# Gated linear attention: state products by strips of two heads, other PSUM banks, stage borders reordered

**Trace summary.** One profiled execution on the slowest core, in us unless ns is written; L12 is line 12 of the kernel. 1 busy time (PEld: TensorE's weight loads), 2 busy tenths in 40 slices (PEclk: granted clock), 3 DMA queues, 4 the chain that ended last, 5 costly groups with the idle time before them and its releaser, 6 DMA issues.

```text
span 1608.9 us, 30608 instructions
## 1 busy us (share of the span) xinstructions
PE 1579.4 (98%) x12274; PEld 1276.0 (79%) x12274; DVE 852.1 (53%) x1320; ACT 570.7 (35%) x990; POOL 167.5 (10%) x190
## 2 busy tenths in 40 slices
PE   7999999999999999999999999999999999999998
PEld 5787887777777778777777788888888888888886
DVE  5555445466787977978887351331515142241513
ACT  4333334275564745646565421111111111111111
POOL 4771000100111101201020000000000000000000
PEclk9999999999999999999999999999999999999999
DMA  7544333100120201202122523030301203030200
GB/s 176 152 131 84 78 85 86 59 27 11 50 85 0 85 27 58 85 0 85 61 77 104 160 92 138 0 137 0 137 0 36 100 0 137 0 137 0 89 16 26
DMA packets 50699, 113.15 MB, mean 70 GB/s; under 512 B 13321, under 2 KB 24665, under 8 KB 42466
## 3 DMA queue, kind: packets, MB, share of 16 engines
q1 hardware_dynamic: 47906, 99.95, 19.5%
q10 hardware_dynamic: 1152, 8.39, 1.3%
q0 software_dynamic: 1600, 4.25, 0.9%
HBM read 78.98 MB, written 33.59 MB: 70 GB/s over the span
## 4 chain that ended last, share of the span: by engine, by line
PE 88%; DVE 6%; DMA 2%; ACT 2%; issue 1%; SPq 0%; DVEq 0%; ACTq 0%
PE m_ps L1545 9%; PE m_ps L1547 9%; PE m_ps L1546 9%; PE a_ps L160 7%; PE a_ps L162 7%; PE a_ps L161 7%; PE f_ps L160 5%; PE f_ps L162 5%; PE f_ps L161 5%; PE m_ps L1559 4%; PE m_ps L1560 4%; PE m_ps L1561 4%; PE a_att L1294 3%; PE a_ps L1413 2%; PE a_ps L1315 2%; DVE row L1807 1%
## 5 line engine op out<-in xcount | busy, mean ns | idle before, releaser
L1545 PE MATMUL m_ps<-m_xshi,m_w 128*128 128x512 f32 x680 | 266.3, 392 | 1.8 <-DVE m_w L1536 1.8
L1782 DVE TENSOR_TENSOR m_h<-m_ps,m_silu 128x512 f32<-128x512 f32 x85 | 58.7, 691 | 395.2 <-PE m_ps L1547 395.2
L1547 PE MATMUL m_ps<-m_xshi,m_w 128*128 128x512 f32 x680 | 264.7, 389 | 0.0
L1546 PE MATMUL m_ps<-m_xslo,m_w 128*128 128x512 f32 x680 | 264.6, 389 | 0.0
L1846 ACT ACTIVATE m_silu<-m_ps 128x512 f32<-128x512 f32 x85 | 50.8, 598 | 328.1 <-PE m_ps L1547 328.1
L1545 PEld LDWEIGHTS m_ps<-m_xshi,m_w 128*128 128x128 f32 x680 | 127.7, 188 | 28.4 <-issue 2.5
L1547 PEld LDWEIGHTS m_ps<-m_xshi,m_w 128*128 128x128 f32 x680 | 127.7, 188 | 26.8
L1546 PEld LDWEIGHTS m_ps<-m_xslo,m_w 128*128 128x128 f32 x680 | 127.7, 188 | 26.2 <-issue 0.2
L1110 POOL TENSOR_TENSOR row<-row,a_r 128x512 f32<-128x512 f32 x32 | 51.6, 1642 | 330.0 <-DMA a_r<-scratch_r 330.0
L1031 DVE TENSOR_TENSOR a_a<-a_att,causal 128x1024 f32<-128x1024 f32 x64 | 75.2, 1217 | 11.7 <-PE a_att L1294 11.7
L1855 ACT ACTIVATE m_h0hi<-m_h 128x512 fp32r<-128x512 f32 x46 | 29.1, 633 | 135.2 <-DVE m_h L1782 135.2
(11 more groups left out here) (311 smaller groups left out, 3495.2 us busy)
## 6 DMA issues: line engine op xcount, KB each, us to landing
row<-scratch_xn SPq DMA_DIRECT2D x16, 1024.0 KB, 4.9
row<-scratch_xmid SPq DMA_DIRECT2D x16, 1024.0 KB, 7.2
m_xt<-in_L_attn_W SPq DMA_DIRECT2D x33, 256.0 KB, 2.9
f_xt<-in_L_attn_x SPq DMA_DIRECT2D x32, 256.0 KB, 8.1
scratch_xn<-row SPq DMA_DIRECT2D x8, 1024.0 KB, 9.0
scratch_gate<-row ACTq DMA_DIRECT2D x8, 1024.0 KB, 3.9
scratch_xmid<-row SPq DMA_DIRECT2D x8, 1024.0 KB, 3.9
row<-scratch_gate SPq DMA_DIRECT2D x8, 1024.0 KB, 10.5
```

The costliest lines, as they stand in the source:

```text
L1545: pe.matmul(ps, wh, xh, start=k == 0, stop=False)
L1546: pe.matmul(ps, wh, xl, start=False, stop=False)
L1547: ins = pe.matmul(ps, wl, xh, start=False, stop=k == LAST)
L1782: dve.tensor_tensor(h[n], dense.region(f"b{j}"), silu[n], ALU.mult).then_inc(dense.taken_sem(f"b{j}"), 1)
```

**Starting point.**

- median of 3 runs: 1610.52 us (1609.8 to 1611.31)
- the profiled execution's own time: 1610.95 us
- its span: 1608.9 us
- PE (TensorE matmul) busy: 1579.4 us, 98%
- DVE (VectorE) busy: 852.1 us, 53%
- ACT (ScalarE) busy: 570.7 us, 35%
- POOL (GpSimd) busy: 167.5 us, 10%
- granted TensorE clock: 0.998 of full speed
- TensorE's share of the chain that ended last: 88%

**Reference program.**

```python
xn = layernorm(x)                                  # x: 8 rows of 512 tokens x 512
# attention, on xn: 16 heads, keys of 16, values of 32
xn1 = rmsnorm(xn, ln1_w)
q, k, v = xn1 @ Wq, xn1 @ Wk * 32 ** -0.5, xn1 @ Wv
gk = log_sigmoid(xn1 @ Wkg1 @ Wkg2 + bkg2) / 16
g = xn1 @ Wg + bg
def step(S, inp):                                  # over the tokens, a state 16 x 32 for each head
    qt, kt, vt, gt = inp
    S = S * exp(gt)[..., None] + kt[..., None] * vt[..., None, :]
    return S, einsum('bhk,bhkd->bhd', qt, S)
o = silu(g) * layernorm_of_each_head(o)
s = xn + o @ Wo
s = s + silu(rmsnorm(s, ln2_w) @ W1) * (rmsnorm(s, ln2_w) @ W3) @ W2
# gate, on xn: a router over 8 experts of rank 64
h = relu(xn @ fW1 + fb1)
alpha = softmax(h @ fW2 + fb2)
gate = silu(sum over k of alpha_k * U_k @ (V_k @ xn))
out = x + s * gate
```

**Modification.**

- The state holds two heads for each strip of 32 key rows (`[128, 2, 64]`), and is multiplied with the queries by tiles of 32 rows x 64 columns, four strips to a group, into two banks (`a_mix`, EVEN and ODD).
- The turned keys go to the second half of the ODD bank. In chunks 1 and 2 they are turned after the next row's part, and the state product waits for their copy by ScalarE.
- The ring of three banks is replaced by fixed places: two banks, and for the late results (`z`, `v1`, `v2`, `g0` to `g2`) the four banks of the attention weights.
- The inner gate `u` comes out of TensorE in four copies, is copied once by ScalarE, and VectorE subtracts in one of them.
- At the border of f and a VectorE no longer clears the attention banks, and TensorE waits for them after `v0`. Table loads move to the split of the row. At the border of a and m some weight loads come earlier and one result lies in another slot.
- GpSimd's preparation of the attention weights waits at each piece for the statistics of a later row of stage f.

```diff
@@ weights
-    w["wkg1"] = sb("wkg1", [P, KT, 32 + RANK], F32R)
+    w["wkg1"] = sb("wkg1", [P, KT, 4 * RANK], F32R)
@@ prepare_attention_weights
+    cost = {"wkg1": 0, "wk": 1, "wq": 1, "wv": 4, "wg": 2, "wo": 2}
+    done = list(itertools.accumulate(cost[name] for name, _, _ in jobs))
     for n, (name, src, kt) in enumerate(jobs):
+        w["statistics"](pool, 1 + max(done[n] - 1, 0) // 8)
         if n + 1 < len(jobs):
             load(n + 1)
@@ phase_a
-        state = [sb(f"state{n}", [P, GR, HG * VH]) for n in range(2)]
+        state = [sb(f"state{n}", [P, GR, 2 * VH]) for n in range(2)]
-        psum = [ctx.enter_context(nc.psum_tensor(f"a_ps{b}", [P, 512], F32))[:] for b in range(4)]
+        psum = [ctx.enter_context(nc.psum_tensor(f"a_ps{b}", [P, 512], F32))[:] for b in range(2)]
+        ps_mix = ctx.enter_context(nc.psum_tensor("a_mix", [P, 2, 512], F32))[:]
+        EVEN, ODD = 0, 1
+        places = {result: n for n, results in enumerate((
+            ["k0", "ds0", "var0", "q0", "ds2", "var2", "var3", "v3", "o0", "o2"],
+            ["k1", "u", "ds1", "var1", "q1", "ms", "v0", "g3", "o1", "o3"],
+            ["z0", "g0"], ["z1", "g1"], ["v1", "g2"], ["v2"])) for result in results}
+        turned = Regions(count, "kt", [ps_mix[:, ODD, GR * P:]], list(range(NC - 1)))
-        mix = Regions(count, "mix", psum[3:4], list(range(NC)))
+        mix = Regions(count, "mix", [ps_mix[:, :, 0:QD // 2 * P]], list(range(NC)))
+        def statistics(eng, i):
+            eng.wait_ge(*f.count.at("mv", i))
@@ VectorE
             def inner_gate(i, at=dense):
-                dve.wait_ge(*at.ready("u", i))
-                ps = at.region("u")[0:RANK]
-                dve.tensor_copy(u[0:RANK], ps).then_inc(count.sem("uhi"), 1)
-                dve.tensor_copy(u[64:64 + RANK], ps).then_inc(count.sem("uhi"), 1)
-                dve.tensor_copy(u[96:96 + RANK], at.region("u")[32:32 + RANK]).then_inc(count.sem("uhi"), 1)
+                low = slice(2 * RANK, 3 * RANK)
                 dve.wait_ge(*count.at("uhi", i))
-                dve.tensor_tensor(u[32:32 + RANK], ps, u[0:RANK].bitcast(F32), ALU.subtract).then_inc(at.taken_sem("u"), 1)
+                dve.tensor_tensor(u[low], at.region("u")[low], u[low].bitcast(F32), ALU.subtract).then_inc(at.taken_sem("u"), 1)
@@ VectorE, body
-                        for g in range(GR):
-                            ins = dve.tensor_tensor(new[:, g, :].rearrange("p (h o v) -> p h o v", o=2, v=VH),
-                                                    bcast(ds[:, g], 1, HG // 2),
-                                                    bcast(hmask.rearrange("p (h o) -> p h o", o=2), 3, VH), ALU.mult)
-                            if g == 0:
-                                ins.then_inc(count.sem("first"), 1)
-                        ins.then_inc(dense.taken_sem(f"ds{c}"), 1)
+                        dve.tensor_tensor(new.rearrange("p g (o v) -> p g o v", v=VH), ds,
+                                          bcast(bcast(parity, 1, GR), 3, VH), ALU.mult).then_inc(dense.taken_sem(f"ds{c}"), 1)
@@ ScalarE
+            def inner_gate(i, at=dense):
+                act.wait_ge(*at.ready("u", i))
+                act.activation(u[0:4 * RANK], at.region("u")[0:4 * RANK], ACT.Copy).then_inc(count.sem("uhi"), 1)
+            def keys(i, c):
+                act.wait_ge(*turned.ready(c, i))
+                act.activation(flat(kt_sb), turned.region(c), ACT.Copy).then_inc(turned.taken_sem(c), 1)
@@ ScalarE, body
-                    for part in (("k0", "k1"), ("c1",), ("q0",), ("q1",))[c]:
+                    if c == 1:
+                        squares(i, (2,))
+                    for part in (("k0", "k1"), ("u",), ("q0",), ("q1",))[c]:
                         ahead(part)
+                    if 0 < c < NC - 1:
+                        keys(i, c)
@@ TensorE, body
-                    if c + 1 < NC:
-
+                    if c == 0:
                         pe.wait_ge(*count.at("mkh", i))
-                        pe.wait_ge(*dense.free(f"kt{c}", i))
-                        ps = dense.region(f"kt{c}")
-                        for g in range(GR):
-                            ins = pe.transpose(ps[:, g * P:(g + 1) * P], khat[:, gcs[g], :], ident)
-                        ins.then_inc(dense.ready_sem(f"kt{c}"), 1)
-                        for part in (("k0", "k1"), ("u",), ("q0",))[c]:
-                            ahead(part)
-                    if c + 1 == NC:
-                        ahead("q1")
+                        pe.wait_ge(*mix.free(c, i))
+                        turned_keys(i, c)
+                    for part in (("k0", "k1"), ("u",), ("q0",), ("q1",))[c]:
+                        ahead(part)
+                    if 0 < c < NC - 1:
+                        pe.wait_ge(*mix.taken(c - 1, i))
+                        turned_keys(i, c)
                     if c > 0:
                         variance(i, c - 1)
...
+                    if 0 < c < NC - 1:
+                        pe.wait_ge(*turned.taken(c, i))
...
                     if c > 0:
-                        for quad in range(QD):
-                            g, first_head = quad * HQ // HG, quad * HQ % HG
-                            pe.matmul(ps[:, quad, :], state[c % 2][:, g, first_head * VH:(first_head + HQ) * VH],
-                                      qhat[:, gcs[g], :], start=quad == 0, stop=True, skip_group_check=True)
+                        for g in range(GR):
+                            for strip in range(4):
+
+                                rows, at = slice(H32 * strip, H32 * (strip + 1)), H64 * (strip % 2)
+                                pe.matmul(ps[2 * g + strip // 2][at:at + H64], state[c % 2][rows, g, :],
+                                          qhat[rows, gcs[g], :], start=g == 0, stop=True, skip_group_check=True,
+                                          tile_position=(H32 * strip, at))
@@ TensorE, border of f and a
-            pe.wait_ge(s_mean8, 1)
-            for part in ("v0", "v1", "g"):
+            pe.wait_ge(s_parity, 4)
+            parts["v0"](0)
+            for m in range(KT):
+                pe.wait_ge(*f.dense.taken(f"u{m}", NB - 1))
+            for part in ("v1", "g"):
                 parts[part](0)
+
+            pe.wait_ge(*dense.taken(f"g{LAST - 1}", 0))
```

More of the change, by code:

```diff
@@ L1 @@
+import itertools
 from contextlib import ExitStack
@@ L270, in prepare_attention_weights @@
     step(pool.memset(w["wkg2"].bitcast(F32), 0.0))
-    step(pool.memset(w["wkg1"].bitcast(F32), 0.0))
     RANK, KD = Wkg2.shape
-    small = w["stage"][0:RANK, 1, 0:KD]
+    small = w["stage"][0:4 * RANK, 1, 0:KD]
     sources = {"wkg1": Wkg1, "wk": Wk, "wq": Wq, "wv": Wv, "wg": Wg, "wo": Wo}
@@ L297, in prepare_attention_weights @@
         if name == "wkg1":
-            hi, lo = (w[name][:, kt, at:at + cols] for at in (0, 32))
+            hi, lo = w[name][:, kt, 0:RANK], w[name][:, kt, 3 * RANK:]
+            step(pool.tensor_copy(w[name][:, kt, 0:3 * RANK].rearrange("p (n r) -> p n r", r=RANK), bcast(s, 1, 3)))
         else:
             hi, lo = (part[:, kt, 0:cols] for part in w[name])
-        step(pool.tensor_copy(hi, s))
+            step(pool.tensor_copy(hi, s))
         step(pool.tensor_tensor(lo, s, hi.bitcast(F32), ALU.subtract))
-    pool.dma_start(small, Wkg2).then_inc(s_small, 16)
+    for n in range(4):
+        pool.dma_start(small[n * RANK:(n + 1) * RANK], Wkg2).then_inc(s_small, 16)
     for dst, src in ((w["bkg2"], bkg2), (w["bg"], bg), (w["ln1"], ln1_w)):
         pool.dma_start(dst, src.rearrange("(m p) -> p m", p=P), allow_slow_non_contiguous=True).then_inc(s_small, 16)
[L306 to L309, removed]
+    pool.wait_ge(s_small, 16 * 7)
+    wkg2 = w["wkg2"][0:4 * RANK, :]
+    step(pool.tensor_copy(wkg2, small))
+    step(pool.tensor_tensor(wkg2[0:2 * RANK], small[0:2 * RANK], wkg2[0:2 * RANK].bitcast(F32), ALU.subtract))
+    step(pool.tensor_copy(wkg2[0:RANK], small[0:RANK]))
     pool.sem_inc(w["ready"], 1)
@@ L837, in phase_a @@
                           ("decay", 1), ("m64", 3), ("m32", 3), ("mdk", 1), ("mdq", 2), ("mkh", 1), ("mqh", 1),
-                          ("state", GR * (NC - 2)), ("first", NC - 1), ("weighing", NC),
+                          ("state", GR * (NC - 2)), ("weighing", NC),
                           ("sq", NC), ("rn", NC), ("og", 2 * NC), ("oghi", NC), ("oglo", NC)):
@@ L844, in phase_a @@
         assert GR == 2 and NC == 4
[L846 to L849, removed]
+        order = [("k0", ["k0"]), ("k1", ["k1"]), (None, ["ds0"]), ("u", ["u"]), (None, ["var0", "ds1"]),
+                 ("q0", ["q0"]), (None, ["var1", "ds2"]), ("q1", ["q1"]), (None, ["var2", "ms"]),
+                 ("z", zs), ("v0", values[:1]), (None, ["var3"]), ("v1", values[1:]), ("g", gates),
@@ L853, in phase_a @@
-        dense = Regions(count, "dense", psum[0:3], sum((results for _, results in order), []), sum(early.values(), []))
```

(66 more changed lines are left out.)

39 lines of the change are left out of this document (19 added, 20 removed).

**Effect.** The edit hardly moved the run time (-0.28%).

The kernel after takes 1608.05 us as the median of 16 runs (1604.37 to 1612.9), the kernel before beside it 1612.97 us (16 runs). The ratio is 0.9972, 95% interval 0.9963 to 0.9982: about 4.5 us faster, where 10.5 us was forecast, and outside the range of 1593 to 1606 us.

The account below looks back on a forecast made before the run. TensorE, busy 98% of the span, was taken to set the time. 1610.5 - 12 (strips) + 2 (keys' copy) - 1 (borders and start) = 1599.5 us; predicted 1600 us, range 1593 to 1606.

Parts of the forecast that it names:

- The state product by strips: Attention rows: state times queries in 32x64 strips, four at a time, 25.2 us before, 12.9 after in eight rows, 12 gained.
- The copy of the keys between transposes and state product: Attention chunks 1 and 2: TensorE waits for ScalarE's copy, 0 to 0.2 us, sixteen times, about 2 us lost.
- VectorE: Attention rows: a quicker TensorE meets no later mask product, as VectorE loses about 3 us of work a row; no loss.
- The step that failed: Whole kernel: besides the state product and keys' copy, only stage borders and start change the time, 1 us gained in all.
- The stage borders: Stage borders and start: cleared banks, table loads and weight preparation leave some waits; 1 us gained in all.
- The base: Whole kernel before the change: 1610.5 us, the time from which the forecast's gains and losses were counted.
- The strongest way to slower: State product: strips sharing columns or banks bring nothing, keys' copy waits 0.3 us sixteen times: 1615 us; chance of slower 0.06.

**Why the prediction was right in its direction and wrong in its size.**

**The state product by strips: right in its mechanism, too high in its size.** It was forecast that 32x64 tiles run four at a time and save 12 us, less 2 us for the moved copy of the keys. The product's busy time in seven rows fell from 22.1 to 14.0 us. A row of the attention loop fell from 66.1 to 64.65 us, 1.43 us, which would be 11.4 us for eight rows. With full tiles put back and all else kept, the row took 65.75 us, so 1.10 us of the 1.43 come from the strips, 8.8 us for eight rows. The term of 12 us was too high (42 ns for an instruction, where 33 were taken from the tiled product with the values), and the rest of the change added 0.33 us for each row. These rows are of one profiled execution each. By the medians the kernel with full tiles is only about 3 us slower than the change; this gap is not explained. The Trainium skill, "TensorEngine Tiling (Array Packing)", section "Tiling Modes", lists 32x64 among the configurations and says that different tiles can run their weight loads and matmuls in parallel. The trace agrees, with 22.1 us against 14.0 for twice the instructions.

**The copy of the keys between transposes and state product: nearly a tie, as forecast.** Forecast was up to 0.2 us for each of sixteen chunks, 2 us in all. The state product starts 0.95 us after the variance product, before 0.86. The third state product of a row, which waits for no copy, is later by as much (1.41 against 1.33), so no cost of the copy itself is shown.

**VectorE: right.** No loss was forecast, because it gets less work. Its busy time fell by 31 us, and in the attention stage its mask held TensorE up once, for 0.5 us in the last row.

**The step that failed: that nothing else changes except at the stage borders, for a gain of 1 us.** The forecast was 10.5 us faster, and the kernel is 4.5 us faster. The sum took all eight rows to gain alike and put any wait for code at nothing. The main cause of the missing time is that TensorE waits for its own code in the last attention row, by about 4.5 us more than before. The last row is a copy of the body behind the loop, run once, so its instructions are loaded while they run, in pieces of 16 KB (eight between 789 and 885 us in the profile after, none between 420 and 789). A block of attention weights is 128 very short matmuls with their weight loads, and runs in 1.62 us in the loop. In the last row the four blocks took 7.3 us together before; with the change (measured at full clock, with the pacing left out) they took 12.1 us, 4.8 us more. TensorE's waits by issue, which no other engine ends, are 5.1 us after and 0.6 before in that row, and in the first row, ahead of the loop, 2.4 after and 1.2 before. The stretch from the last key gates in the loop to stage m grew from 88.0 to 94.0 us (to 92.6 at full clock, with the pacing left out) although its own work became shorter.

That it is code loading, and not the work of the change, is shown by three kernels that shift code. The kernel after with 128 instructions added ahead of everything loaded nine pieces again in each row of the loop, where it loads none otherwise, and waited 16.5 us by issue in six rows. The kernel before, with 136 instructions added ahead of the last row's first block, waited 3.4 us there instead of 0.6 and was slower by a ratio of 1.0022 (1.0009 to 1.0035), a part of which is the added work. The kernel after with 192 instructions added at that place ran its third block in 1.62 us instead of 2.9 and its second and fourth in 3.55 and 3.77. The full tiles, put back, still left 5.8 us of such waits in the first and the last row against 7.5 with the strips, so the denser instructions of the strips are a small part. Place is not all of it. The kernel before with only GpSimd's pacing added has the same code for TensorE, and yet the third block of its first row took 1.62 us instead of 2.97. Which block waits stays open: I named the blocks from the times of the loads, and named them wrong twice.

The Trainium skill, "Runtime: NRT & Kernel Launch", section "Instruction fetch mechanics", says that TensorE holds 2048 instructions, refilled in blocks of 16 KiB or 256 instructions, and that the cost of crossing a block is mostly hidden. The traces agree on the 16 KiB; on the hiding they differ, with 5.1 us of waits in one row and 16.5 us in a shifted loop, and the measurement decides.

**A second loss, smaller and less sure: the clock.** The forecast had no term for it. In the profile after it went to 1.2 GHz for 6.8 us behind a wait of 2.1 us in stage f, and for 3.4 us behind a code wait of 1.5 us in the last row. Over all runs the granted clock was 0.9967 on average after (16 runs) and 0.9978 before (28 runs). Taken as lost time, that is an estimate of 1608 x 0.0033 = 5.3 us against 3.6, so 1.7 us more; it is rough, because the low stretch at the very end costs little. A slow stretch in the last row also followed the code waits with full tiles put back (6.8 us at 1.2 GHz) and with 192 instructions added there (3.4 us). Code waits do not always bring it: the profiled execution with the pacing left out has the same waits and a clock of 1.000. This part was not isolated. The Trainium skill, "TensorE: Matmul & The Clock Gate", part 1, has two states for the clock, 1.2 and 2.4 GHz. The trace agrees: float32r matmuls that start every 0.23 us start every 0.43 us in the slow stretch.

**The stage borders.** Forecast was 1 us gained. At the border to stage m a wait of 1.8 us for weights disappeared. At the start nothing was gained: the first key gates came at 401.7 us instead of 398.9, mostly by the slow clock; with the pacing left out, at full clock, they came at 399.9. I then blamed the pacing, and that was wrong too: leaving it out gave 1607.44 us against 1608.05, and the kernel before with pacing alone has a ratio of 0.9982 (0.9966 to 0.9997).

**The base.** The prediction started from 1610.5 us, three runs. The kernel before has a median of 1613.0 over 16 runs, so the ratio is the fairer measure: 0.9935 forecast, 0.9972 measured. The sum, as forecast and as single traces show it: eight rows -10 against -11.4; the last row's code +0 against +4.5; the first row's code +0 against +1.2; borders -1 against -2; clock +0 against +1.7. That makes -6, where 4.5 us (by the ratio) to 4.9 (by the medians) were measured. The 1 to 1.5 us between are not assigned.

The strongest way to slower that was named, strips that don't overlap, did not come. The loss came from a side that the profile before could have hinted at: 3.0 us for the third block of the first attention row and 2.44 us for the second of the last, against 1.62 us in the loop.

**What to carry to other kernels.**

Look at the copies of a loop's body that run once, ahead of the loop or behind it: a block of very short matmuls there can take twice its time because its code comes too late, and an edit ahead of it can move the waits. Compare the same block in the loop and outside it before a gain is multiplied by all rows. When a small edit moves a tuned kernel by a few microseconds, read the waits by issue and the instruction queue before an engine is blamed, and read the same stretch in several kernels before a single stall in one profile is explained.

**What the runs showed of the hardware that I had not expected.**

- A loop whose code stayed on the chip (no load between 420 and 789 us) loaded nine pieces of 16 KB in each round after 128 instructions were put ahead of the program, and its round grew from 64.65 to 68.2 us.
- 128 semaphore increments in a row on TensorE ran from 0.9 to 20.3 us, about 150 ns each, and delayed its first matmul by 19.0 us, because VectorE waited for a signal behind them.
- The same code on TensorE, with only GpSimd's work at other times, ran the third block of the first attention row in 1.62 us instead of 2.97.
- Nearly equal executions of one kernel spread over 8 us (1604.4 to 1612.9), and the granted clock goes with it: 1.000 in the fastest, 0.994 in the two slowest.
